# Moving the waits and the index loads of a fused LoRA-MLP kernel with GpSimd gathers

**Profiler page.** One profiled execution on the slowest core, in us unless ns is written; L12 is line 12 of the kernel. 1 busy time (PEld: TensorE's weight loads), 2 busy tenths in 40 slices (PEclk: granted clock), 3 DMA queues, 4 the chain that ended last, 5 costly groups with the idle time before them and its releaser, 6 DMA issues.

```text
span 277.5 us, 4782 instructions
## 1 busy us (share of the span) xinstructions
PE 261.6 (94%) x1655; PEld 234.7 (85%) x1655; DVE 130.3 (47%) x249; ACT 93.1 (34%) x172; POOL 38.5 (14%) x43
## 2 busy tenths in 40 slices
PE   5999999999999999999999996799999999999980
PEld 5676889878798877988788996799999999999970
DVE  1728953405137050461466972272543535253675
ACT  3519524011212020240527660325151515241343
POOL 2614002100021000200000100331303031112000
PEclk9799999999999999999999999799999999999997
DMA  5898529735369747397175553552303040201007
GB/s 187 250 389 315 177 85 286 196 101 167 98 197 271 200 134 197 102 301 209 32 179 202 159 162 85 137 161 55 103 26 115 13 128 0 76 15 63 0 10 296
DMA packets 39328, 40.77 MB, mean 147 GB/s; under 512 B 8242, under 2 KB 29234, under 8 KB 39314
## 3 DMA queue, kind: packets, MB, share of 16 engines
q1 hardware_dynamic: 36784, 32.59, 39.8%
q0 software_dynamic: 2240, 8.00, 8.8%
q10 hardware_dynamic: 290, 0.02, 0.1%
HBM read 32.72 MB, written 7.86 MB: 146 GB/s over the span
## 4 chain that ended last, share of the span: by engine, by line
PE 78%; DMA 7%; SPq 5%; issue 2%; DVE 2%; POOL 2%; ACT 2%; ACTq 0%; DVEq 0%; POOLq 0%
PE bank L891 37%; PE bank L983 21%; PE bank L1011 9%; PE bank L908 6%; SPq L331 4%; DMA b_raw<-b_gu,pair_rows 3%; DMA act_T<-turned 3%; PE bank L876 2%; DMA act_T<-wgu 2%; PE bank L998 2%; POOL a_raw L409 2%; ACT bank L626 1%; PE bank L1005 1%; SPq L284 1%; DVE b_split L257 1%
## 5 line engine op out<-in xcount | busy, mean ns | idle before, releaser
L891 PE MATMUL bank<-w_split,x_split 128*128 128x512 f32 (+1 forms) x576 | 125.4, 374 | 2.0 <-ACT w_split L254 2.0
L891 PEld LDWEIGHTS bank<-w_split,x_split 128*128 128x128 f32 x576 | 102.4, 190 | 20.9 <-issue 3.2
L983 PE MATMUL bank<-w_split,b_split 128*128 128x288 f32 (+1 forms) x336 | 50.2, 302 | 0.0
L983 PEld LDWEIGHTS bank<-w_split,b_split 128*128 128x128 f32 (+1 forms) x336 | 46.4, 193 | 0.0
L686 DVE TENSOR_TENSOR act_stage<-act_stage,bank 128x512 f32<-128x512 f32 (+1 forms) x24 | 14.3, 638 | 53.8 <-ACT act_stage L480 36.4
L480 ACT ACTIVATE act_stage<-bank 128x512 f32<-128x512 f32 (+1 forms) x24 | 12.2, 559 | 54.1 <-PE bank L908 54.0
L983 PE MATMUL bank<-w_split,at_first 128*128 128x288 f32 x192 | 26.9, 296 | 0.0
L423 POOL DMA_INDIRECT b_raw<-b_gu,pair_rows x12 | 12.3, 1028 | 99.4 <-DVE b_split L257 92.2
L983 PEld LDWEIGHTS bank<-w_split,at_first 128*128 128x128 f32 x192 | 25.8, 188 | 0.2 <-issue 0.2
L1011 PE MATMUL bank<-w_split,b_split 128*128 128x288 f32 x168 | 24.2, 297 | 0.0
L1011 PEld LDWEIGHTS bank<-w_split,b_split 128*128 128x128 f32 x168 | 22.8, 188 | 0.0
(11 more groups left out here) (84 smaller groups left out, 208.8 us busy)
## 6 DMA issues: line engine op xcount, KB each, us to landing
turned<-act_stage SPq DMA_DIRECT2D x8, 512.0 KB, 3.2
act_T<-turned SPq DMA_DIRECT2D x64, 64.0 KB, 3.2
wd_raw<-wdT SPq DMA_DIRECT2D x5, 512.0 KB, 4.7
x_raw<-xT SPq DMA_DIRECT2D x8, 256.0 KB, 3.2
act_T<-wgu SPq DMA_DIRECT2D x8, 256.0 KB, 5.6
act_T<-wgu SPq DMA_DIRECT2D x4, 512.0 KB, 7.5
act_T<-x_tok SPq DMA_DIRECT2D x8, 256.0 KB, 3.0
out<-act_T SPq DMA_DIRECT2D x8, 256.0 KB, 2.4
```

The source lines that it names most:

```text
L891: last = pe.matmul(acc(j, gu, u), x_part(u, xs, c), w_part(j, c, ws, gu), start=(c == 0 and (xs, ws) == (0, 0)), stop=False)
L983: last = pe.matmul(bank[2 * q + half][:, 0:HALF], at_part(as_, k, k + 1)[0:r, :], wd_split[0:r, k, ws, wd_cols(q, half)], start=(k == 0 an ...
```

**Starting point.**

| | before |
|---|---|
| time, median of 3 runs | 279.21 us (278.86 to 279.82) |
| the profiled execution's own time | 279.65 us |
| its span in the profile | 277.5 us |
| mean granted TensorE clock | 0.982 |
| PE busy | 261.6 us, 94% |
| DVE busy | 130.3 us, 47% |
| ACT busy | 93.1 us, 34% |
| POOL busy | 38.5 us, 14% |
| chain that ended last | PE 78%, DMA 7%, SPq 5%, DVE 2%, POOL 2%, ACT 2%, issue 2% |

**Computes.**

```python
# x: (32, 32, 512) f32, idx: one of 16 adapters for each batch of 32 tokens, rank 16, LORA_SCALE 0.5, F = 1376
def lora_add(base, inp, A, B):
    Ab, Bb = A[layer_idx][lora_indices], B[layer_idx][lora_indices]
    t = jnp.einsum('bri,bni->bnr', Ab, inp)
    return base + jnp.einsum('bor,bnr->bno', Bb, t) * SCALE
gate = lora_add(jnp.einsum('bnh,fh->bnf', x, W_gate), x, A_gate, B_gate)
up   = lora_add(jnp.einsum('bnh,fh->bnf', x, W_up), x, A_up, B_up)
act  = jax.nn.silu(gate) * up
down = lora_add(jnp.einsum('bnf,hf->bnh', act, W_down), act, A_down, B_down)
# the second layer, on down, 64 clusters over its 512 outputs:
dots  = softmax(down @ centroids.T / TEMPERATURE)
hits  = dots > THRESHOLD
dense = down @ weight.T + bias
out   = x + where(any(hits, 1)[:, None] & any(hits, 0)[assignments][None, :], dense, 0)
```

**Patch.** Five places change. ScalarE's wait for all 12 turned thirds ahead of the loop of the down phase becomes, in each step of that loop, a wait for 3 (i + 2) of them, behind the copy of td_T. The loads of idx_all and idx_rep move from ScalarE's queue to SyncE's, behind the load of x of block 1. VectorE works out the row numbers behind the second split of x and not ahead of the first. GpSimd issues the gather of B of step 0 first and then the four gathers of A of block 1, and no longer waits there for the second piece of the weights. SyncE waits for B of step 0 to land before it issues the weights of third 2.

```diff
--- before.py
+++ after.py
@@ -293,6 +293,8 @@
         load_w0(sp, 0, 0)
         load_w0(sp, 0, 1)
         load_x(0, 1, 1)
+        sp.dma_start(idx_all[:, :], idx.partition_broadcast(P)).then_inc(ld_idx_all, 16)
+        sp.dma_start(idx_rep[:, :], idx_rows).then_inc(ld_idx_rep, 16)
         for c in range(2, HC):
             load_w0(sp, 0, c)
         for c in range(2):
@@ -300,6 +302,7 @@
         load_a(0, 0, 0)
         for c in range(2, HC):
             load_w0(sp, 1, c)
+        sp.wait_ge(ld_b[0], 16)
         for c in range(HC):
             load_w(1, c)
         sp.wait_ge(ld_w[1][HC - 2], 16)
@@ -403,15 +406,7 @@
         pool.wait_ge(consts, 4)
         pool.affine_select(out=own_batch[:, :, :, :], in_=own_batch[:, :, :, :], compare_op=ALU.is_ge, fill=0.0,
                            base=SEQ - 1, pattern=[[0, 2], [SEQ, BPB], [0, 2 * RANK]], channel_multiplier=-1).then_inc(consts, 1)
-        pool.wait_ge(a_rows_ready, 1)
-        pool.wait_ge(ld_w[0][1], 16)
-        for b in range(BPB):
-            pool.indirect_dma_start(
-                out=a_raw[:, 1, b, :, :].rearrange("p c r -> p (c r)"), out_offset=None, in_=a_gu.rearrange("l p n -> (l p) n"),
-                in_offset=bass.IndirectOffsetOnAxis(ap=a_rows[:, b:b + 1], axis=0)).then_inc(ld_a_first, 16)
         pool.wait_ge(rows_ready, 2)
-
-
 
         for g in range(STEPS):
             i, j = divmod(g, THIRDS)
@@ -423,6 +418,12 @@
             pool.indirect_dma_start(
                 out=b_raw[:, B_HOME[j], 0:2 * WIDTH[j]], out_offset=None, in_=b_gu[j],
                 in_offset=bass.IndirectOffsetOnAxis(ap=pair_rows[:, i:i + 1], axis=0)).then_inc(ld_b[j], 16)
+            if g == 0:
+                pool.wait_ge(a_rows_ready, 1)
+                for b in range(BPB):
+                    pool.indirect_dma_start(
+                        out=a_raw[:, 1, b, :, :].rearrange("p c r -> p (c r)"), out_offset=None, in_=a_gu.rearrange("l p n -> (l p) n"),
+                        in_offset=bass.IndirectOffsetOnAxis(ap=a_rows[:, b:b + 1], axis=0)).then_inc(ld_a_first, 16)
 
         def bias_and_x(m):
             pool.wait_ge(at_lo, 3 * m + 3)
@@ -559,9 +560,10 @@
             act.wait_ge(shifted, part + 1)
             act.activation(expd[:, n0:n1, :], expd[:, n0:n1, :], ACT.Exp, scale=1.0 / TEMPERATURE).then_inc(exp_done, 1)
 
-        def step(n, q, loads):
+        def step(n, q, loads, thirds):
             m, qm = n - 1, 1 - q
             copy_td_T(m)
+            act.wait_ge(turned_in, READS * thirds)
             act.wait_ge(d_group, 3 * n + 1)
             at_group_hi(n + 1, 0)
             copy_down(m, qm)
@@ -573,8 +575,6 @@
             act.wait_ge(d_group, 3 * n + 3)
             at_group_hi(n + 1, 2)
 
-        act.dma_start(idx_all[:, :], idx.partition_broadcast(P)).then_inc(ld_idx_all, 16)
-        act.dma_start(idx_rep[:, :], idx_rows).then_inc(ld_idx_rep, 16)
         act.dma_start(idx_sb[0:1, :], idx.rearrange("(a n) -> a n", a=1)).then_inc(ld_idx, 16)
         act.wait_ge(ones_ready, 1)
         act.activation(warm[:, :], ones[:, 0:1], ACT.Silu)
@@ -596,10 +596,9 @@
         for k in range(1, 3):
             act.wait_ge(d_group, k + 1)
             at_group_hi(1, k)
-        act.wait_ge(turned_in, READS * STEPS)
         with act.Fori(0, PAIRS - 1) as i:
             for q in (1, 0):
-                step(2 * i + 2 - q, q, i + 2 - q + (q == 1) * 1)
+                step(2 * i + 2 - q, q, i + 2 - q + (q == 1) * 1, THIRDS * (i + 2))
 
         m, n = BLOCKS - 2, BLOCKS - 1
         copy_td_T(m)
@@ -690,10 +689,10 @@
                 dve.transpose(flat, flat).then_inc(act_turned, 1)
 
         def first_steps():
-            adapter_rows()
             split_x_lo(0, 0)
             split_w_lo(0, 0, 2)
             split_x_lo(0, 1)
+            adapter_rows()
             split_w_lo(0, 2, 2 * HC)
             dve.wait_ge(consts, 5)
             adapters_in(0)
```

**Outcome.** New time over old: 1.0084, so slower.

The change made the kernel slower: 280.81 us (median of 7, 280.12 to 282.86) beside 278.86 us before (277.96 to 279.82), a ratio of 1.0084 with a 95% interval of 1.005 to 1.0118. All ratios here leave out the runs in a slow state, more than 1.5% above the fastest of the same kernel: one of ten with A gathered ahead of B, two of ten with the start alone changed.

What follows compares the result with a forecast made beforehand. TensorE was taken to bound the kernel nearly throughout. The middle's -1.2 us and the start's -0.6 sum to -1.8, with a small part of the other 1.7 by its chance: 277.3 us, range 275.6 to 279.0.

Steps and rivals of the forecast that it cites:

- A's last gather lands near 18 to 19: Start: A's last gather, which took 6.4 us to 18.99, lands near 18 to 19 despite later issue, weights held until B lands.
- The way to the other side: Start: A's last gather takes 6.4 us from 16, lands at 22.4; TensorE stands 3.4 us more; 281.4 us (any slowdown: 0.09).
- the index rows come behind x: Start: index rows come at about 9.4 us; GpSimd issues B at 10, the last of A near 15.3 instead of 12.52.
- in the middle 3.9 us of idle and 1.7 us of clock go: Middle: both go, but a new idle of some 2.7 us before block 2 brings the lower clock again; net 1.2 us.
- 0.5 to 0.8 us of small waits between 18.5 and 25.4 us go: Start: B arrives early, so these small TensorE waits go, counted as -0.6 us.

**Why the prediction was wrong.**

The forecast was 277.3 us (275.6 to 279.0), faster; measured were 280.81 beside 278.86, 0.84% slower. The main cause is the last of the four gathers of A (the adapter rows of the first projection) for block 1. It is issued at 14.27 us, 1.75 us later than before, since the gather of B now goes ahead of it, and it still shares the DMA queues with the 2 MB of weights of third 2, of which three pieces of four went ahead of it. It took 6.4 us to land. TensorE came to it at 16.5 us, stood idle 4.3 us and then ran at half clock. With the weights held until A, not B, had landed, the same gather issued at 14.24 us landed within 2.4 us and the kernel took 277.62 us (ratio to before 0.9962); with A gathered ahead of B again it took 278.32 us (0.9967); with all else but the wait of the middle undone 278.83 us (0.9987); with the start alone changed 281.29 us (1.0075).

The profiled executions in the order of how far ahead of the last gather the weights went (us; a minus means behind it):

| kernel | gather issued | weights ahead by | issue to landing | landed |
|---|---|---|---|---|
| no hold on the weights | 14.51 | 3.15 | 6.0 | 20.5 |
| before, with the wait of the middle moved | 12.57 | 1.70 | 6.0 | 18.6 |
| before | 12.52 | 1.43 | 6.3 | 18.8 |
| changed | 14.27 | 1.28 | 6.4 | 20.7 |
| index loads first again | 15.99 | 0.20 | 4.9 | 20.9 |
| start alone changed | 14.39 | -0.27 | 4.2 | 18.6 |
| weights held until A landed | 14.24 | -2.41 | 2.4 | 16.6 |
| A gathered ahead of B | 12.53 | -5.35 | 2.8 | 15.3 |

- That A's last gather lands near 18 to 19, since third 2's weights are held until B lands: **this step failed.** It holds only if B lands behind the issue of the last gather of A. But B, issued at 8.82 us ahead of the weights, landed in 4.1 us, where behind them, issued at 13.77, it had taken 7.6. So B was there at 12.9, the weights went at 12.99, and the last gather at 14.27 took the 6.4 us it had taken before, to 20.7. Removing the hold changed nothing (280.67 us). With the start alone changed, one execution had B land late, the weights go 0.3 us after the last gather, and A there at 18.68: what was forecast does happen, in some executions. What could have been read ahead: B is first in the queue, so nothing tied the end of the hold to the last of A.
- The way to the other side, in which A's last gather still takes 6.4 us, TensorE stands 3.4 us more and the time is 281.4 us: the mechanism is what happened, and the gather's time was right to the tenth; every way to a slower kernel together had been given 0.09. That its total came within 0.6 us of 280.81 is partly luck. The issue was at 14.27 and not 16, and the data came 1.85 us later than before, not 3.4. The rest of the 3.57 us lost at the start is 1.72 us, most of it the lower clock behind the idle, a term that neither the forecast nor this rival had for the start.
- That the index rows come behind x, so that B is issued at 10 us and the last of A near 15.3: they were issued at 8.82 and 14.27. The forecast counted only how late the rows come. Unforeseen, x of block 0 was there 2.2 us earlier (2.7 us from issue to landing, before 4.9; the split started at 3.50 us, before at 5.73). Before the change TensorE stood 2.0 us ahead of its first projection and ran at the lower clock from 9 to 11 us (0.50); after it it ran at full clock there, and it came to the A matmuls at 15.47 us and not 17.46. The wait for A ate that.
- That in the middle 3.9 us of idle and 1.7 us of clock go and a new idle of 2.7 us for the adapters of block 2 comes, net 1.2 us: the mechanism was right. Its own rows had the split end at 182.17 us, so the start it gave for TensorE, 181.95, was 0.2 us too early; that makes the gain 2.7 us and the net 1.0. The new idle was 2.86 us, and the 24 matmuls behind it took 4.98 us instead of 3.34. In the traces this part won 2.66 us and lost 1.64, net 1.0; alone it measured 0.25 us of median, with an interval that holds both 1.0 us and none. The lower clock came back in some of the traces only: behind idles of 2.50, 2.86 and 2.97 us it did, behind 2.37 and 2.83 us it did not.
- That 0.5 to 0.8 us of small waits between 18.5 and 25.4 us go: not in the changed kernel. With A held apart from the weights, the second step began at 23.26 us, 2.2 us ahead of before, yet the third at 37.53 against 38.12, as third 2's B and third 3's weights then came late. Even a repaired start is worth little: 277.62 us, whose interval (0.9921 to 1.0003) just reaches the kernel before.

By the Trainium skill, "DMA: Bandwidth & Descriptors", section "Queues, rings and completion order", each DMA engine takes turns between the queues it has work for, a packet at a time. The traces agree in kind: in the changed kernel the gather behind the weights was slowed (6.4 against 2.4 us) but landed at 20.7 us, ahead of the last piece of third 2's weights, issued near 14.3 and landed 7.9 us later.

Open: what the index loads are worth in the time. With them put first again x came at 5.78 us and the span of the profiled execution was near the changed kernel's, 279.6 against 279.9 us, but the four times lay at 282.1 to 286.0 us, two of them 2.5 us or more above their span, where the changed kernel has 1.9 to 2.3.

**What to carry to other kernels.**

A transfer that is held to keep it away from another must be tied to the last one it is to spare, and not to one that comes before it in the same queue: the first lands sooner once it is spared, and lets the load go just ahead of the last. Moving a wait pays only up to the next thing in some engine's issue order: here 3.9 us of idle became 2.4 to 3.0 us, and 3.8 in one trace, some 12 us later. And an advance at the start is worth what is left of it a few steps on, so read the start of the third step too, not the second alone.

**What the runs showed of the hardware.**

Two small index loads (16 KB and 4 KB, each to 128 partitions) issued beside x at 0.8 and 1.25 us cost x of block 0 some 2.2 us (4.9 us from issue to landing against 2.7): its split started at 5.73, 5.77 and 5.78 us in the three profiled kernels that have them there, and at 3.44 to 3.50 us in the five that issue them behind x of block 1.

Idles of TensorE of 2.50, 2.86 and 2.97 us were followed by a granted clock of 0.50 in these traces, and idles of 2.37 and 2.83 us were not. Two at the start were too: 1.97 us in the kernel before, and 2.16 us with the index loads first again. The longer ones (3.4, 3.8, 3.9, 3.9 and 4.3 us) all were. In the middle the lower clock cost 1.5 to 1.7 us each time; at the start it cost 1.7 us in the changed kernel and 0.9 us in the one without the hold.

VectorE's subtraction of two SBUF tiles (128x704) takes 0.89 us, and took 1.94 us where it began 0.08 us behind an addition of GpSimd. In the changed kernel VectorE's began first (184.77 us, GpSimd's at 185.19): it took 0.89 us, and GpSimd's addition 1.60 us and not some 1.28. The timelines of VectorE and of GpSimd in the kernel with the weights held for A:

```profile
181.20 1.94 DVE L257 TENSOR_TENSOR w_split<-a_raw,w_split 128x704 fp32r<-128x704 f32 x1 [5.56 <-ACT w_split L254]
```

```profile
181.12 1.27 POOL L431 TENSOR_TENSOR act_T<-wd_raw,act_T 128x512 f32<-128x512 f32 x1 [3.66 <-DMA act_T<-x_tok]
```

The lengthening, 1.05 us, is close to what was left of GpSimd's operation (181.12 + 1.27 - 181.20 = 1.19 us). The Trainium skill, "SBUF — State Buffer", section "Who interferes with whom", states that a `tensor_tensor` with both inputs in SBUF contends with GpSimd's reads; the trace agrees. It sat on the path here: TensorE's idle ahead of block 2 was 3.8 us in that execution, not 2.4 to 3.0.
